# Two graph layers on one core: loads issued behind a group's first tile, strip ends spread over five groups, constants filled by VectorE

**Profiler page.** How to read it: one execution, slowest core, us unless ns; L and a number is a source line. 1 busy time by engine, 2 the same in 40 slices (tenths; PEclk the granted TensorE clock), 3 DMA queues, 4 the chain that set the end, 5 groups by cost and what they waited for, 6 DMA issues and landing times.

```text
span 1238.7 us, 18156 instructions
## 1 busy us (share of the span) xinstructions
PE 1131.3 (91%) x7151; PEld 476.5 (38%) x7165; DVE 979.7 (79%) x556; ACT 907.8 (73%) x1178; POOL 32.6 (3%) x56
## 2 busy tenths in 40 slices
PE   3888889889889988999899889999999899999998
PEld 1333343334323433343344434444444344444443
DVE  6578788888977798879787888788877977778786
ACT  2667767777777777777787677777777777678864
POOL 3000010000000000000000000000000000000000
PEclk9989999999999999999999999999999999999999
DMA  8669888997899779967986787678776777449782
GB/s 339 224 249 357 315 309 325 347 340 272 330 352 332 268 282 361 340 228 302 351 294 238 282 315 289 240 261 324 257 258 256 283 287 268 180 160 393 269 290 84
DMA packets 44835, 354.67 MB, mean 286 GB/s; under 512 B 6672, under 2 KB 7696, under 8 KB 28368
## 3 DMA queue, kind: packets, MB, share of 16 engines
q10 hardware_dynamic: 28512, 298.86, 65.4%
q1 hardware_dynamic: 15040, 50.74, 10.9%
q0 software_dynamic: 1200, 3.93, 1.0%
HBM read 311.53 MB, written 40.89 MB: 285 GB/s over the span
## 4 chain that ended last, share of the span: by engine, by line
PE 61%; DMA 19%; DVE 7%; ACT 7%; issue 4%; SPq 1%; POOL 0%; ACTq 0%; DVEq 0%; POOLq 0%
PE l L494 22%; PE rank L472 11%; DMA mask<-before 9%; DMA adj<-adj_t 9%; PE part L510 7%; PE tot L457 5%; PE part L667 4%; PE rank L667 4%; ACT code L736 3%; DVE deg_acc L996 2%; PE part L472 2%; PE e L531 1%; PE e L556 1%; ACT before L700 1%; SPq L316 1%
## 5 line engine op out<-in xcount | busy, mean ns | idle before, releaser
L494 PE MATMUL l<-adj,h_all 128*64 128x512 f32 x2048 | 537.8, 605 | 0.1
L996 DVE TENSOR_TENSOR deg_acc<-deg_acc,adj 128x4096 f32<-128x4096 f32 x117 | 517.0, 4418 | 0.0
L982 DVE TENSOR_SCALAR mask<-adj 128x3072 bf16<-128x3072 f32 x128 | 225.1, 1758 | 158.9 <-DMA adj<-adj_t 101.9
L472 PE MATMUL rank<-mask,here 128*64 128x512 bf16 x1272 | 250.0, 391 | 56.2 <-DMA mask<-before 47.5
L731 ACT ACTIVATE w_direct<-rank 128x512 int16<-128x512 f32 x324 | 187.2, 598 | 41.8 <-PE rank L472 36.0
L736 ACT ACTIVATE code<-rank 128x1024 uint8<-128x1024 f32 (+1 forms) x180 | 162.6, 910 | 65.9 <-PE rank L472 65.4
L494 PEld LDWEIGHTS l<-adj,h_all 128*64 128x64 f32 x2048 | 148.1, 140 | 80.2 <-issue 12.9
L472 PEld LDWEIGHTS rank<-mask,here 128*64 128x64 bf16 x1272 | 72.7, 110 | 260.7 <-DMA mask<-before 68.6
L709 ACT ACTIVATE mask<-adj 128x1024 bf16<-128x1024 f32 x128 | 135.3, 1057 | 34.1 <-issue 28.4
L510 PE MATMUL part<-w_direct,support 128*64 128x512 bf16 x864 | 129.5, 379 | 0.0
L700 ACT ACTIVATE before<-tot,before_bias 128x512 bf16<-128x512 f32 x128 | 87.8, 686 | 56.0 <-PE tot L457 54.7
(11 more groups left out here) (159 smaller groups left out, 824.8 us busy)
## 6 DMA issues: line engine op xcount, KB each, us to landing
adj<-adj_t ACTq DMA_DIRECT2D x124, 2048.0 KB, 8.6
codes<-code ACTq DMA_DIRECT2D x74, 512.0 KB, 7.3
adj<-codes SPq DMA_DIRECT2D x40, 512.0 KB, 5.3
adj<-adj_t SPq DMA_DIRECT2D x4, 2048.0 KB, 17.6
mask<-codes SPq DMA_DIRECT2D x16, 512.0 KB, 5.4
code<-codes SPq DMA_DIRECT2D x9, 512.0 KB, 5.2
deg_acc<-codes SPq DMA_DIRECT2D x9, 512.0 KB, 5.3
mask<-before SPq DMA_DIRECT2D x256, 4.0 KB
```

The source lines that it names most:

```text
L472: ins = nc.tensor.matmul(bank[rows, chunks[c]], matrix[:, rows], mask[:, n % RING, k, chunks[c]], start=True, stop=True, skip_group_check= ...
L494: ins = nc.tensor.matmul(l0_ps[halves[c], :], h_all[:, place(tau), :], adj[:, n % SLOTS, cols], start=tau == 0, stop=True, skip_group_chec ...
L982: nc.vector.tensor_scalar(mask[:, n % RING, 0:OWN_TILE, :].rearrange("p k i -> p (k i)"), adj[:, n % SLOTS, 0:OWN_TILE * STRIP], 0.0, None ...
L996: nc.vector.tensor_tensor(deg_acc[:], deg_acc[:], adj[:, n % SLOTS, :], ALU.add).then_inc(deg_added, 1)
```

**Starting point.**

- time before, median of 3 runs: 1238.83 us (1237.81 to 1239.29)
- profiled execution's own time: 1240.43 us
- its span: 1238.7 us
- TensorE (PE) busy: 1131.3 us, 91%
- VectorE (DVE) busy: 979.7 us, 79%
- ScalarE (ACT) busy: 907.8 us, 73%
- GpSimd (POOL) busy: 32.6 us, 3%
- DMA: 354.67 MB, mean 286 GB/s

**Task.**

```python
def _L0_gnn_ref(features, adj, W):
    deg = jnp.sum(adj, axis=1, keepdims=True)
    neigh = adj @ features / (deg + 1.0)
    return jnp.concatenate([features, neigh], axis=-1) @ W.T

def _L1_gnn_ref(input, adj, weight, bias):        # MAX_NEIGH = 100, DECAY = 0.5
    support = input @ weight
    mask = (adj != 0).astype(support.dtype)
    rank = jnp.cumsum(mask, axis=1)
    deg = rank[:, -1:]
    k = jnp.minimum(deg, float(MAX_NEIGH))
    pos = rank - (deg - k)
    w = mask * jnp.where(pos > 0, DECAY ** (k - pos), 0.0)
    return w @ support + bias

h = jnp.maximum(_layernorm(x), 0.0)
x = x + _L0_gnn_ref(h, adj, L0_gnn_W)
h = jnp.maximum(_layernorm(x), 0.0)
x = x + _L1_gnn_ref(h, adj, L1_gnn_weight, L1_gnn_bias)
```

**Change tried.**

- ScalarE issues the load for group n+4 behind the two relus of group n's first tile, not after the group's last work.
- In the last group of a strip both halves of the first tile's `rank` go ahead of the next group's `l0`.
- The end of a strip, which took groups 0 to 3 of the next one, takes groups 0 to 5. On VectorE `x1_sum` is split into three parts for groups 0, 1 and 2, behind the row sums; the later parts move to groups 3 and 4, and TensorE's and ScalarE's parts move with them.
- The small transfers of the first `support` rows are issued by GpSimd's queue instead of SP's.
- Constants that GpSimd filled (`later`, `later_z`, `ones`, `below`, `steps_z`) are filled by VectorE ahead of its first work, with a semaphore `fills`; GpSimd keeps `here`, `here_z` and two selects on `steps_z`.
- ScalarE's first `before` goes ahead of the squares of piece 2.
- The seventh strip has 10 direct groups instead of 12 (52 direct in all instead of 54, so 76 stored instead of 74).

```diff
...
@@ -60,7 +59,7 @@
 ACT_DECODES = (2, 4)
 
 
-DIRECT_GROUPS = (0, 2, 4, 6, 8, 10, 12, 12)
+DIRECT_GROUPS = (0, 2, 4, 6, 8, 10, 10, 12)
 
 
 def build_program(nc, x_t, adj_t, rows_t, w_t, weight, bias, out_t):
...
@@ -325,22 +325,11 @@
                     sp.dma_start(wn[rows, half, :], weight).then_inc(par_in, 16)
                     sp.dma_start(bias_col[rows, :], bias.unsqueeze(1)).then_inc(par_in, 16)
 
-            def first_supports(e):
-
-                sp.wait_ge(lo_done, e + 1)
-                for half in range(2):
-                    row = own(e).start + half * (TILES // 2)
-                    rows = support[0:1, own(e), :].rearrange("p (t half) f -> p half t f", half=2)[:, half]
-                    for c in range(2):
-                        sp.dma_start(support_v[F * c + row:F * c + row + TILES // 2, c, :], rows).then_inc(support_v_in, 16)
-
             put_before(0)
             for n in range(total):
                 s, g = divmod(n, groups)
                 if n + 1 < total:
                     put_before(n + 1)
-                if s and g == SUPPORTS_AT:
-                    first_supports(s - 1)
                 if n == 1:
                     load_parameters()
 
@@ -365,9 +354,6 @@
                         sp.wait_ge(dec_dve, decoded(by_dve, old))
                     if by_act[old]:
                         sp.wait_ge(dec_act, decoded(by_act, old))
-                if m == groups - 2:
-
-                    first_supports(strips - 1)
                 sp.dma_start(code_rooms[slot][0], codes[stored_before[s] + g]).then_inc(code_in[slot], 16)
 
             last = strips - 1
@@ -385,6 +371,15 @@
                 ins.then_inc(pool_chain, 1)
                 pool.wait_ge(pool_chain, steps[0])
 
+            def first_supports(e):
+
+                pool.wait_ge(lo_done, e + 1)
+                for half in range(2):
+                    row = own(e).start + half * (TILES // 2)
+                    rows = support[0:1, own(e), :].rearrange("p (t half) f -> p half t f", half=2)[:, half]
+                    for c in range(2):
+                        pool.dma_start(support_v[F * c + row:F * c + row + TILES // 2, c, :], rows).then_inc(support_v_in, 16)
+
             def diagonal(t, value, base):
 
                 link(nc.gpsimd.affine_select(out=t, in_=t, compare_op=ALU.not_equal, fill=value, base=base,
@@ -394,27 +389,17 @@
             for matrix, unit in ((here, 1.0), (here_z, -1.0 / ZERO_VALUE)):
                 link(nc.gpsimd.memset(matrix[:], -unit))
                 link(nc.gpsimd.memset(matrix[0:1, :], -1.0))
+            for matrix, unit in ((here, 1.0), (here_z, -1.0 / ZERO_VALUE)):
                 link(nc.gpsimd.affine_select(out=matrix[:], in_=matrix[:], compare_op=ALU.is_gt, fill=0.0, base=0,
                                              pattern=[[1, P]], channel_multiplier=-1))
                 diagonal(matrix[:], MAX_NEIGH * unit, 0)
                 link(nc.gpsimd.memset(matrix[:, 0:1], 0.0))
-            for matrix, unit in ((later, 1.0), (later_z, -1.0 / ZERO_VALUE)):
-                link(nc.gpsimd.memset(matrix[:], unit))
-                link(nc.gpsimd.memset(matrix[:, 0:tiles], 0.0))
-                link(nc.gpsimd.memset(matrix[0:1, tiles - 1:tiles], unit))
-            link(nc.gpsimd.memset(ones[:], 1.0))
-            link(nc.gpsimd.memset(below[:], 1.0))
-            link(nc.gpsimd.memset(below[0:1, :], 0.0))
-
-            link(nc.gpsimd.memset(steps_z[:], 0.0))
-            rows = steps_z[:, 0, :].rearrange("p (c q) -> p c q", c=2)
-            link(nc.gpsimd.memset(rows[0:F, 0], float(P)))
-            link(nc.gpsimd.memset(rows[F:P, 1], float(P)))
-            link(nc.gpsimd.affine_select(out=rows, in_=rows, compare_op=ALU.is_ge, fill=0.0, base=-GROUP,
-                                         pattern=[[-F, 2], [-GROUP, F // GROUP]], channel_multiplier=1))
-            rows = steps_z[:, 1, :].rearrange("p (c q) -> p c q", c=2)
-            link(nc.gpsimd.affine_select(out=rows, in_=rows, compare_op=ALU.not_equal, fill=1.0, base=-OWN_TILE,
-                                         pattern=[[-F, 2], [-GROUP, F // GROUP]], channel_multiplier=1))
+            pool.wait_ge(fills, 2)
+            for half, value, base in ((0, 0.0, -GROUP), (1, 1.0, -OWN_TILE)):
+                rows = steps_z[:, half, :].rearrange("p (c q) -> p c q", c=2)
+                compare = ALU.is_ge if half == 0 else ALU.not_equal
+                link(nc.gpsimd.affine_select(out=rows, in_=rows, compare_op=compare, fill=value, base=base,
+                                             pattern=[[-F, 2], [-GROUP, F // GROUP]], channel_multiplier=1))
             nc.gpsimd.nop().then_inc(consts, 1)
 
             for matrix in (w1, w2, wn, ident, half_ones, support_v):
@@ -434,6 +419,9 @@
                 if s:
                     pool.wait_ge(rank_v_ready, s)
                 pool.dma_start(adj_v[:], rows_t[s]).then_inc(adj_v_in, 16)
+                if s:
+                    first_supports(s - 1)
+            first_supports(strips - 1)
             for s in range(strips - 1):
                 pool.wait_ge(y_ready, s + 1)
                 pool.dma_start(out_t[:, s * TILES:(s + 1) * TILES, :], t_a[:] if s % 2 == 0 else t_c[:]
@@ -590,10 +578,11 @@
                                            skip_group_check=True)
                 ins.then_inc(own_ps, 1)
 
-            end_at = {(0, 0): [end_agg], (1, 3): [end_h1t], (2, 1): [end_support], (2, 3): [end_own]}
+            end_at = {(0, 0): [end_agg], (4, 0): [end_h1t], (4, 2): [end_support], (4, 3): [end_own]}
             early_at = {(12, 1): [end_ht], (13, 1): [end_linear], (15, 2): [end_degree]}
 
             pe.wait_ge(consts, 1)
+            pe.wait_ge(fills, 2)
             nc.tensor.matmul(e0_ps[:, 0:1], here[:], below[:], start=True, stop=True).then_inc(rank_bias_ps, 1)
 
             totals(0)
@@ -614,9 +603,13 @@
                     totals(n + 1)
                 for k in range(GROUP):
                     rank(n, k, 0)
+                    opens = g == groups - 1 and k == 0
+                    if opens:
+                        rank(n, k, 1)
                     if n + 1 < total:
                         l0(n + 1, k)
-                    rank(n, k, 1)
+                    if not opens:
+                        rank(n, k, 1)
                     if k == totals_at:
                         totals(n + 1)
                     for t in waiting:
@@ -795,8 +788,8 @@
                 nc.scalar.activation(piece_st[:, 5, pieces[q][0]:pieces[q][1]], piece_st[:, 3, pieces[q][0]:pieces[q][1]],
                                      ACT.Abs_reciprocal_sqrt).then_inc(std_ready, 1)
 
-            end_at = {(0, 1): [partial_copy], (0, 2): [rank_v_copy], (1, 0): [x1_std], (2, 0): [h1t_copy],
-                      (2, 2): [support_hi], (3, 1): [support_lo, own_copy]}
+            end_at = {(0, 1): [partial_copy], (0, 2): [rank_v_copy], (3, 0): [x1_std], (4, 1): [h1t_copy],
+                      (4, 3): [support_hi], (5, 1): [support_lo, own_copy]}
             early_at = {(12, 3): [ht_copy]}
             squares_at = {(0, 3): 3, (2, 0): 4}
             x_std_at = {(1, 3): 3, (2, 2): 4}
@@ -806,9 +799,9 @@
             piece_std(0)
             piece_std(1)
             find_zeros(0)
-            piece_squares(2)
             act.wait_ge(biases_ready, 2)
             fetch_before(0)
+            piece_squares(2)
             find_zeros(1)
             piece_std(2)
             for n in range(total):
@@ -832,6 +825,8 @@
                     if k == 0 and n + 2 < total:
                         find_zeros(n + 2)
                     relu(n, k, 1)
+                    if k == 0 and n + SLOTS < total:
+                        load(n + SLOTS)
                     if k == 0 and n and not is_direct(n - 1):
                         store(n - 1)
                     if (k, 1) == fetch_at:
@@ -849,8 +844,6 @@
                                 part(s - 1)
                     for part in early_at.get((g, k), []):
                         part(s)
-                if n + SLOTS < total:
-                    load(n + SLOTS)
             e_last = strips - 1
             partial_copy(e_last)
             rank_v_copy(e_last)
@@ -949,6 +942,7 @@
             def biases():
 
                 dve.wait_ge(consts, 1)
+                dve.wait_ge(dve_step, steps[0])
                 nc.vector.tensor_reduce(before_bias[:], steps_z[:].rearrange("p a q -> p (a q)"), AX_X, ALU.add
                                         ).then_inc(biases_ready, 1)
                 dve.wait_ge(rank_bias_ps, 1)
@@ -1021,7 +1015,7 @@
                 settled()
                 nc.vector.reciprocal(st[:, 10, 0:TILES], st[:, 9, 0:TILES]).then_inc(r_ready, 1)
 
-            def x1_sum(e):
+            def x1_mix(e):
 
                 dve.wait_ge(lin_done, e + 1)
                 dve.wait_ge(agg_done, e + 1)
@@ -1033,10 +1027,16 @@
```

(42 more changed lines are left out.)

**Estimate beforehand.** TensorE was taken to bound the kernel, starved in the first strips by late loads. 1239 - 24 - 8 - 3 = 1204 us, stated as 1207 for the DMA limit, range 1184 to 1236.

**After the run.**

| | before | after |
|---|---|---|
| median time | 1239.06 us (1237.81 to 1240.9) | 1202.06 us (1196.47 to 1202.45) |
| span of the profiled execution | 1238.7 us | 1200.7 us |

A forecast was written before the change was run, and what follows sets the result against it.

The forecast's parts named there:

- Late loads: Between 60 and 415 us, loads start too late and starve TensorE; issuing them some 6 us earlier takes back 24 us.
- The spread strip ends: At the end of each strip, spreading its work over more groups lies off the path and gains zero.
- What it waits for should be done by then: At ScalarE's earlier load issue, the work it waits for should be done, since VectorE is busy for only 79%.
- The rival that the prediction named: ScalarE, standing at the load for row sums, delays relus about 0.1 us in each of 128 groups: 1250 us; slower 0.12.
- the later term: From 415 to 1110 us, the earlier loads take back 8 of TensorE's 36 idle us.
- The 3 us that the prediction added: Added to the sum of 1204 us, giving 1207, since some of what is freed will meet the DMA limit.
- The start: Fills leave GpSimd's chain and first counts no longer follow a square, so ranks start an estimated 3 us before 29.47 us.
- Two groups from direct to stored: About 2.4 us of products each go, and the second phase grows by 2.1 us each: zero net.

**Why the prediction was right, and which of its steps were not.**

**The time: right, in part by luck.** 1207 us was forecast, with a range of 1184 to 1236; 1202.06 us was measured. The prediction gave 32 us to loads that start sooner (24 in the early part of the run, 8 later). By itself the early load was worth 17 us; what was missing came from the spread strip ends, which the prediction put at zero. So the sum came out near because one term was too large and another too small.

**Late loads: right.** The prediction said that TensorE starved because a load was issued too late to land before its masks were due, one group period later. Issuing it behind the first tile took VectorE's wait for loads from 101.9 to 15.8 us; the whole change with the load put back had 105.2 us of it and took 1241 us against 1238 us for the kernel before.

**The spread strip ends "lie off the path: zero": wrong, and the largest error.** The early load alone on the kernel before took 1220 us, a gain of 17 us (ratio 0.9852), although it removed the wait for loads as fully (16.3 us left). The changed kernel with only its strip ends put back took 1220 us as well. So the main cause of the 37 us is two things that work together: the loads' early issue is worth about half, and spreading the strip ends makes the other half, but only with it: everything but the early load gained nothing (ratio 1.0032). The early load with the spread ends and nothing else of the change was not run.

**"What it waits for should be done by then, since VectorE is busy for only 79%": true of the changed kernel, but not for that reason.** The prediction meant that ScalarE, whose queue issues the load, would find VectorE's row sum of the group already made. The share is an average. With the early load and the strip ends in their old place, the row sum that the load needs stood, in a strip's second group, behind the whole norm of the strip end. ScalarE stood at the load there, once in each of seven strips (18.6 us in all; 2.45 us in the strip followed), TensorE waited for the next relus (16.0 us in all; 2.09 us there), and in that strip it then ran below its full clock (0.83 and 0.89 in the two stretches of 6 us with the wait and behind it). In the changed kernel neither wait shows, because the row sum goes ahead of the strip end's part. The rival that the prediction named, ScalarE standing at the load, was thus real where the ends were not spread; its price, 1250 us, was not: with the ends put back the time was 1220 us. In strips 1 to 7 TensorE's idle time, over the first 118 us of each, was 49.6 us with the ends put back and 38.9 us after; its busy time for the same 5718 products fell too, from 855.6 to 847.5 us, at the higher clock. Together that is the 18.8 us by which these strips differ (905.2 and 886.4 us).

Of the clock, the Trainium skill's page "TensorE: Matmul & The Clock Gate" (Part 1, "What's actually happening") says that it stands at 1.2 GHz after idleness and is let up to 2.4 GHz by activity. The traces agree in part. With the ends put back, a wait of 2.1 to 3.0 us in each of seven strips was followed or met by a lower granted clock in five, and the ranks' products took 0.64 us instead of 0.41 in the strip followed; with the row sums moved ahead and nothing spread, a wait of 3.4 to 3.9 us in each of seven strips went with a lower clock in six, once 0.54 over 6 us. In the remaining three the clock stayed at 1.00, so such a wait does not bring it down every time. Values between 0.5 and 1 are read here as means of stretches that hold both levels.

**Row sums first is not enough.** With the early load, moving the row sums ahead of the norm, but leaving TensorE's transposes in the second group, took 1232 us: the load was passed in time, and TensorE waited for the transposes' input instead (24.6 us in all over seven strips). The strip end has to leave room on both sides: behind the row sums on VectorE, and groups later on TensorE.

**Sizes by strip: the later term was the wrong one.** For the early strips the prediction took back 24 us between 60 and 415 us and 3 at the start; strips 0 to 2 gained 24.9 us, and 23.3 us with the early load alone (its profiled execution took 1215 us). For the later part it said 8 us; strips 3 to 7 gained 16.9 us, but with the early load alone only 0.6 us, and with only the strip ends put back nothing (658.7 us against 657.9 before). In the later strips the gain thus needs the spread ends, which the term left out. That gain more than made up for what the start did not bring. The 3 us that the prediction added because some of what is freed would meet the DMA limit were not tested.

**The start: wrong.** The prediction had ranks start 3 us earlier, since VectorE takes over fills and ScalarE's first counts no longer stand behind a square. The counts were issued 5.6 us earlier and landed at the same time, so ranks began at 29.38 instead of 29.47 us. The two small transfers sat 9.98 us behind 2 MB loads issued before them on the same queue. With two of those loads put behind them, ranks began by 25.24 us; that the whole time gained from it (1197.9 against 1202.1 us) is not shown, since the intervals of the two ratios overlap. The Trainium skill's page "DMA: Bandwidth & Descriptors" ("Queues, rings and completion order") says that SP and ScalarE each own one row of rings, and that a ring's descriptors are consumed in order; the 9.98 us, and their end when the loads were moved, agree.

**Two groups from direct to stored: zero net, not refuted.** The second phase grew by 3.7 us, where 4.2 were forecast. In the strip whose two groups moved, strip 6, TensorE's busy time fell from 128.46 to 125.23 us, 3.2 us where 4.8 were forecast. What that was worth in time is not told apart: strip 6 became shorter by 3.5 us, its neighbours by 2.9 and 2.0.

**What stays open.** With the load behind the third tile, strips 1 to 7 were as fast as with the first (884.1 and 886.4 us), but strip 0 took 160.6 instead of 147.5 us, with TensorE's clock at 0.76 between 40 and 76 us. That stretch begins with a stop of TensorE of 4.07 us that the profile ties to nothing; whether the load's place or something else brings it about is not shown.

**What to carry to other kernels.**

Compare the time from a load's issue to its landing with the time until its first reader: where they are equal, issue it earlier before looking at bandwidth. Here a load on ScalarE's queue made ScalarE stand for what the slot waited for (18.6 us over seven strips with the ends not spread), so first move the work that frees the slot ahead of rare long work, and then move the readers of that long work later by as much. A mean busy share says nothing about the one group in sixteen where the slot is freed late.

**What the runs showed of the hardware.**

A wait of 2.1 to 3.9 us of TensorE often cost more than itself. With the strip ends put back the granted clock of the stretches of 6 us with it and behind it fell to between 0.79 and 0.92 in five strips of seven; with the row sums moved ahead and nothing spread it fell in six of seven, once to 0.54. In the other three the clock stayed at 1.00, as it did in the changed kernel, whose idle time at that place was about 1 us a strip. A pair of 4 KB transfers took 9.98 us behind loads of 2 MB on the same queue, and 4.41 us when it was issued 5.7 us later.
